# Four consecutive tokens per partition, one strict triangle product a batch, and another order of the mixer's steps

### What does this kernel compute?

```python
# layer 0 mixer; x is (8, 512, 256), already normalised
q, k, v = jnp.split(jnp.einsum('btd,ed->bte', rms_norm(x), w_qkv), 3, axis=-1)
w = jnp.exp(rms_norm(k))
kv = jnp.cumsum(w * v, axis=1)
y = jax.nn.sigmoid(rms_norm(q)) * kv / (jnp.cumsum(w, axis=1) + 1e-06)
u, g = jnp.split(jnp.einsum('bte,fe->btf', y, w_swiglu), 2, axis=-1)
s = x + jnp.einsum('btd,ed->bte', u * jax.nn.silu(g), w_out)
# layer 0 experts: each expert takes its 64 most probable tokens of each sequence
gate = jax.nn.silu(jnp.einsum('becd,edf->becf', expert_inputs, w1))
expert_out = jnp.einsum('becf,efd->becd', gate * jnp.einsum('becd,edf->becf', expert_inputs, w2), w3)
# layer 1: attention without a mask, and 8 experts of which each token takes 2
```

### Which lines change?

Every tile now holds token `4*p + t` on partition `p`, so a partition has four consecutive tokens. The sum over the tokens of one partition is made by three additions, and one product with a strict triangle gives what all partitions ahead add to it. The division adds this total to the running sums itself, and so has five operations where it had four. `order` is written out per expert: mixer steps stand after up steps only, 8 for each pair of experts. Divisions, exponentials and squares take other places on their engines. Loads and stores through `tiled` move four rows (4 KB) per partition in one piece, where they moved four pieces of 1 KB; the sorted rows `xs` keep the old form. The triangle constant is strict from the start, which spares layer 1's routing one operation.

```diff
-            nc.scalar.activation(k.logits[:], B[6][:], ACT.Copy).then_inc(lg_sb, 1)
+            nc.scalar.activation(k.logits[:].rearrange("e (p t) -> e t p", t=T), B[6][:].rearrange("e (t p) -> e t p", t=T), ACT.Copy).then_inc(lg_sb, 1)
...
-    mixing = [("qkv", 0, t) for t in range(T)]
-    for n in range(NB):
-        if n:
-            mixing += [("qkv", n, 3), ("turn", n - 1, 0), ("gates", n - 1, 0), ("gates", n - 1, 1), ("out", n - 1, 0)]
-        mixing += [("sum", n, t) for t in range(T)]
-        if n + 1 < NB:
-            mixing += [("qkv", n + 1, t) for t in range(3)]
-    mixing += [("turn", NB - 1, 0), ("gates", NB - 1, 0), ("gates", NB - 1, 1), ("out", NB - 1, 0)]
...
+    order = []
+    for e in range(E0):
+        now, n = e // 2, e // 2 + 1
+        beside = [[("gates", now, 0)], [("gates", now, 1)], [("out", now, 0)], []] if e % 2 else [[], [], [], [("turn", now, 0)]]
+        if e % 2 and n < NB:
+            beside[3] = [("sum", n, 0)] + [("qkv", n + 1, 0)] * (n + 1 < NB)
+        elif n < NB:
+            for f in range(3):
+                beside[f] = [("qkv", n, f + 1)]
+        for f in range(FC):
+            order += [("up", e, f)] + beside[f]
+        order += [("down", e, 0), ("down", e, 1)]
...
-            def sum_(n, t):
-                pe.wait_ge(kv_done, T * n + t + 1)
...
-                ins = nc.tensor.matmul(MIX[t % 2][:], k.upper[:], wkv[:, t, :], start=True, stop=t == 0)
-                if t:
-                    before = wkv[:, 0, :] if t == 1 else sums[:, t - 2, :]
-                    ins = nc.tensor.matmul(MIX[t % 2][:], k.ones[:], before, start=False, stop=True)
-                ins.then_inc(cum_ps, 1)
+            def sum_(n):
+                pe.wait_ge(sums_done, 3 * (n + 1))
+                pe.wait_ge(s0_done, n)
+                nc.tensor.matmul(MIX[0][:], k.strict[:], wkv[:, T - 1, :], start=True, stop=True).then_inc(cum_ps, 1)
...
-            for t in range(T):
-                sum_(0, t)
+            sum_(0)
             qkv_(1, 0)
             transpose_x(0)
-            qkv_(1, 1)
...
+            def prefix(n):
+                for t in range(1, T):
+                    pool.wait_ge(kv_done, T * n + t + 1)
+                    pool.wait_ge(sums_done, 3 * n + t - 1)
+                    nc.gpsimd.tensor_tensor(wkv[:, t, :], wkv[:, t - 1, :], wkv[:, t, :], ALU.add).then_inc(sums_done, 1)
...
-                own.step(nc.vector.scalar_tensor_tensor(den[:, t % 2, :], bank[:, 0:D], CUM_EPS, eq, ALU.add, ALU.mult))
-                own.wait()
-                own.step(nc.vector.scalar_tensor_tensor(rec[:, t % 2, :], bank[:, 0:D], CUM_EPS, den[:, t % 2, :], ALU.add, ALU.add))
+                own.step(nc.vector.scalar_tensor_tensor(den[:, t % 2, :], total[:, 0:D], CUM_EPS, wkv[:, t, 0:D], ALU.add, ALU.add))
+                if t == 0:
+                    dve.wait_ge(yT_ps, n)
+                own.step(nc.vector.tensor_tensor(y[:, t, :], total[:, D:2 * D], wkv[:, t, D:2 * D], ALU.add))
+                own.wait(1)
+                own.step(nc.vector.scalar_tensor_tensor(rec[:, t % 2, :], qkv[:, t, 0:D], 1.0, den[:, t % 2, :], ALU.add, ALU.mult))
                 own.wait()
                 own.step(nc.vector.reciprocal(den[:, t % 2, :], rec[:, t % 2, :]))
...
-                nc.vector.tensor_tensor(y[:, t, :], bank[:, D:2 * D], den[:, t % 2, :], ALU.mult).then_inc(y_done, 1)
+                nc.vector.tensor_tensor(y[:, t, :], y[:, t, :], den[:, t % 2, :], ALU.mult).then_inc(y_done, 1)
...
             keys_values(0)
-            for t in range(T):
-                divide(0, t)
+            for t in range(1, T):
+                dve.wait_ge(kv_done, t + 1)
+                dve.wait_ge(sums_done, t - 1)
+                nc.vector.tensor_tensor(wkv[:, t, :], wkv[:, t - 1, :], wkv[:, t, :], ALU.add).then_inc(sums_done, 1)
+            divide(0, 0)
             copy_qkv(1, 0)
+            divide(0, 1)
             low_x(0)
-            copy_qkv(1, 1)
...
+                    if i == 0 and a % 2 == 0:
+                        divide(a // 2, 3 if a else 2)
+                    if i == 1 and a == 0:
+                        divide(0, 3)
+                elif kind == "down":
+                    if next_batch(a):
+                        divide(next_batch(a), 1 + i)
+                    if i == 1 and batch_made(a):
+                        keys_values(batch_made(a))
+                    if i == 0 and a + 1 < E0:
                         low_x(a + 1)
...
-        return ap.rearrange("(b t p) d -> b p t d", t=t, p=P)
+        return ap.rearrange("(b p t) d -> b p t d", t=t, p=P)
+
+    def grouped(ap):
+        return ap.rearrange("(g t p) d -> g p t d", t=T, p=P)
```

More of the change, by code:

```diff
@@ L265, in layer0_mix_and_experts @@
     squares = sb("squares", [P, 2, D])
-    qkv, wkv, sums = sb("qkv", [P, T, 3 * D]), sb("wkv", [P, T, 2 * D]), sb("sums", [P, 2, 2 * D])
+    qkv, wkv = sb("qkv", [P, T, 3 * D]), sb("wkv", [P, T, 2 * D])
     den, rec, y = sb("den", [P, 2, D]), sb("rec", [P, 2, D]), sb("y", [P, T, D])
@@ L300, in layer0_mix_and_experts, with batch_made, next_batch @@
     wsw_raw = raw[2][:].rearrange("p (c f) d -> p c (f d)", c=DC)
-    mixing = [("qkv", 0, t) for t in range(T)]
-    for n in range(NB):
-        if n:
-            mixing += [("qkv", n, 3), ("turn", n - 1, 0), ("gates", n - 1, 0), ("gates", n - 1, 1), ("out", n - 1, 0)]
-        mixing += [("sum", n, t) for t in range(T)]
-        if n + 1 < NB:
-            mixing += [("qkv", n + 1, t) for t in range(3)]
-    mixing += [("turn", NB - 1, 0), ("gates", NB - 1, 0), ("gates", NB - 1, 1), ("out", NB - 1, 0)]
[L310 to L314, removed]
+    order = []
[10 more added lines that the diff above has]
+        order += [("down", e, 0), ("down", e, 1)]
+    def batch_made(e):
+        return e // 2 + 1 if e % 2 == 0 and e + 2 < E0 else 0
+    def next_batch(e):
+        return (e + 1) // 2 if e % 2 and e + 1 < E0 else 0
     with nc.Block() as block:
@@ L439, in _ @@
                 elif kind == "sum":
-                    sum_(a, i)
+                    sum_(a)
                 elif kind == "turn":
@@ L462, in squared, with exps_k @@
                     nc.scalar.activation(squares[:, i, :], qkv[:, t, i * D:(i + 1) * D], ACT.Square, accum_out=ssq[:, t, i:i + 1]).then_inc(ssq_done, 1)
-            def exps(n):
+            def exps_k(n):
                 act.wait_ge(scale_done, n + 1)
-                act.wait_ge(cum_ps, T * n)
-                act.wait_ge(sums_done, 2 * n)
+                act.wait_ge(cum_ps, n)
                 act.wait_ge(y_done, T * n)
@@ L470, in exps, with exps_q @@
                     nc.scalar.activation(wkv[:, t, 0:D], qkv[:, t, D:2 * D], ACT.Exp, scale=scale[:, t, 1:2]).then_inc(exp_done, 1)
+            def exps_q(n):
                 for t in range(T):
@@ L526, in _ @@
                 squared(0, i + 1)
-            exps(0)
-            squared(1, 0)
+            exps_k(0)
+            exps_q(0)
             high_x(0)
-            squared(1, 1)
             for kind, a, i in order:
-                if kind == "qkv":
-                    squared(a, i)
-                elif kind == "turn":
+                if kind == "turn":
                     copy_y(a)
@@ L542, in _ @@
                         high_w(i - 2, a + 1)
+                    if i == 3 and batch_made(a):
+                        squared(batch_made(a), 3)
                     expert_gate(a, i)
+                    if i < 3 and batch_made(a):
+                        squared(batch_made(a), i)
                     high_h(a, i)
                 elif kind == "down":
-                    if i == 0 and a % 2 and a + 1 < E0:
-                        exps((a + 1) // 2)
+                    if i == 0 and batch_made(a):
+                        exps_k(batch_made(a))
+                    if i == 1 and batch_made(a):
+                        exps_q(batch_made(a))
                     if i == 0 and a + 1 < E0:
@@ L611, in _ @@
             fetch(0)
-            partial(0)
             fetch(1)
@@ L617, in _ @@
                     factors(a)
-                elif kind == "down" and i == 0 and a % 2 and a + 1 < E0:
-                    partial((a + 1) // 2)
+                elif kind == "down" and i == 1 and batch_made(a):
+                    prefix(batch_made(a))
                 elif kind == "up" and i == 0:
@@ L634, in copy_qkv @@
                     dve.wait_ge(kv_done, T * n)
-                    dve.wait_ge(y_done, T * n)
+                if n:
+                    dve.wait_ge(y_done, T * (n - 1) + t + 1)
                 nc.vector.tensor_copy(qkv[:, t, 0:2 * D], QK[:])
@@ L639, in keys_values @@
             def keys_values(n):
-                dve.wait_ge(cum_ps, T * n)
-                dve.wait_ge(sums_done, 2 * n)
                 for t in range(T):
@@ L647, in divide @@
             def divide(n, t):
-                own = Steps(dve, den_steps, 3, T * n + t)
-                bank, eq = MIX[t % 2], qkv[:, t, 0:D]
```

(34 more changed lines are left out.)

### What did one profiled run look like?

The page is one execution under the profiler, slowest core; times in us unless marked ns, Lnnn a source line. Parts: engine busy times, 40 slices in busy tenths (PEclk is TensorE's granted clock), DMA queues, the critical chain, the costliest instruction groups (busy, mean ns, idle before and its releaser), DMA issues.

```text
span 1756.6 us, 26981 instructions
## 1 busy us (share of the span) xinstructions
PE 1572.0 (89%) x9510; PEld 1133.2 (65%) x9510; DVE 1165.9 (66%) x1839; ACT 920.6 (52%) x1427; POOL 752.8 (43%) x707
## 2 busy tenths in 40 slices
PE   6579999999999549954999999999999999999975
PEld 3257767867877426632677777777777777777631
DVE  5747567567567246747766666777777777777657
ACT  2335545545545223311555556767677767677645
POOL 6406335335434245412323223555656555555410
PEclk9899999999999968985999999999999999999976
DMA  6715536446334268855333344766676666667474
GB/s 218 239 37 116 149 96 141 125 96 144 73 80 101 24 209 284 297 192 135 108 101 113 104 125 134 197 164 184 167 183 172 176 180 177 186 165 198 104 195 153
DMA packets 218918, 265.38 MB, mean 151 GB/s; under 512 B 19616, under 2 KB 160416, under 8 KB 218784
## 3 DMA queue, kind: packets, MB, share of 16 engines
q1 hardware_dynamic: 191904, 227.92, 43.2%
q0 software_dynamic: 26880, 35.73, 11.4%
HBM read 174.30 MB, written 88.75 MB: 150 GB/s over the span
## 4 chain that ended last, share of the span: by engine, by line
PE 38%; SPq 4%; DVE 3%; DMA 2%; ACT 2%; issue 1%; POOL 0%; DVEq 0%; ACTq 0%
PE a_hidden_bank L93 16%; PE a_bank L93 8%; PE a_bank L1516 5%; PE a_max_bank L1485 5%; PE a_score_bank L1506 3%; DMA a_ka<-qk 2%; SPq L1308 2%; SPq L1312 1%; PE a_max_bank L1531 1%; PE a_bank L1523 1%; DVE a_w20lo L1822 1%; ACT a_xThi L1664 1%; DVE a_neg_max L1781 1%; ACT a_prob L1642 0%; DVE a_raw L1829 0%
## 5 line engine op out<-in xcount | busy, mean ns | idle before, releaser
L1642 ACT ACTIVATE a_prob<-a_score_bank 128x1024 f32<-128x1024 f32 x240 | 246.4, 1027 | 245.8 <-PE a_score_bank L1506 197.3
L1781 DVE TENSOR_REDUCE a_neg_max<-a_max_bank 128x2 f32<-128x1024 f32 x249 | 304.2, 1222 | 86.5 <-PE a_max_bank L1485 79.8
L1438 POOL DMA_INDIRECT fs<-a_y,a_token x80 | 126.8, 1584 | 184.8 <-ACT a_y L1690 161.5
L1485 PE MATMUL a_max_bank<-a_ka,a_qa 48*128 48x512 f32 x498 | 127.9, 510 | 21.5 <-DVE a_neg_max L1781 12.4
L1516 PE MATMUL a_bank<-a_prob,a_va 128*32 128x512 f32 x1024 | 145.1, 640 | 0.7 <-ACT a_prob L1642 0.6
L597 POOL DMA_INDIRECT f<-e_ye,c_slot_row x64 | 100.7, 1574 | 84.5 <-issue 64.5
L1804 DVE SCALAR_TENSOR_TENSOR a_tg<-a_tg,a_hidden_bank 128x512 f32<-128x512 f32 x112 | 76.8, 686 | 82.2 <-ACT a_tg L1652 82.2
L1506 PE MATMUL a_score_bank<-a_qa,a_ka 50*128 50x512 f32 x480 | 100.8, 416 | 4.5 <-ACT a_prob L1642 2.4
L697 DVE TENSOR_TENSOR e_h<-e_bank,e_sge 128x512 f32<-128x512 f32 x64 | 44.3, 692 | 89.1 <-ACT e_sge L503 84.5
L356 PE MATMUL e_bank<-m_wqkv,x_rows 128*128 128x512 f32 (+1 forms) x256 | 90.0, 495 | 10.4 <-DVE e_qkv L637 9.1
L1485 PEld LDWEIGHTS a_max_bank<-a_ka,a_qa 48*128 48x128 f32 x498 | 48.0, 189 | 67.7 <-DVE a_neg_max L1781 26.1
(11 more groups left out here) (351 smaller groups left out, 4786.3 us busy)
## 6 DMA issues: line engine op xcount, KB each, us to landing
a_raw<-in_W SPq DMA_DIRECT2D x120, 512.0 KB
e_raw<-in_w SPq DMA_DIRECT2D x48, 512.0 KB, 3.9
a_qa<-qk SPq DMA_DIRECT2D x192, 64.0 KB
a_ka<-qk SPq DMA_DIRECT2D x192, 64.0 KB
xs<-c_pad SPq DMA_DIRECT2D x20, 516.0 KB
a_xg<-xs SPq DMA_DIRECT2D x20, 516.0 KB, 4.8
qk<-p_hi SPq DMA_DIRECT2D x32, 256.0 KB, 5.8
qk<-p_lo SPq DMA_DIRECT2D x32, 256.0 KB, 5.5
```

Source lines behind the costliest of these rows:

```text
L1438: nc.gpsimd.indirect_dma_start(f_rows, bass.IndirectOffsetOnAxis(token[x % 4][:, t:t + 1], 0), y[:, t, :], None, compute_op=ALU.add).then_ ...
L1485: nc.tensor.matmul(max_bank(g, m)[:, s, :], qa[q][rows, p, t * P:(t + 1) * P], ka[q][rows, p, :], start=True, stop=True).then_inc(p1_ps, 1)
L1642: nc.scalar.activation(prob[j % 2][:, 2 * p:2 * p + 2, :], score_bank(g, u)[:], ACT.Exp, scale=float(D) ** -0.5).then_inc(p_done, 1)
L1781: nc.vector.tensor_reduce(neg_max[:, g % 2, :, T * p + t], max_bank(g, m)[:], AX.X, ALU.max, negate=True).then_inc(mx_done, 1)
```

### How fast was the old version?

| | before |
|---|---|
| time, median of 3 runs | 1764.38 us (1763.82 to 1764.56) |
| profiled execution, its own time | 1758.33 us |
| its span | 1756.6 us |
| granted TensorE clock, mean | 0.947 |
| TensorE busy | 1572.0 us (89%) |
| VectorE busy | 1165.9 us (66%) |
| ScalarE busy | 920.6 us (52%) |
| GpSimd busy | 752.8 us (43%) |
| moved by DMA | 265.38 MB, mean 151 GB/s |

### What was predicted before the run?

The prediction took TensorE to bound the dense stretch of mixer and experts (busy 279.00 of 290 us). Its terms, -36.5 - 7 + 8 - 6 - 4, summed to about -46 us, so 1718 us, between 1702 and 1740.

### What happened to the run time?

The kernel now needs 0.9% less time.

| | before | after |
|---|---|---|
| median, device time | 1764.41 us (1763.82 to 1764.56) | 1747.48 us (1745.82 to 1748.23) |
| ratio | | 0.991, 95% interval 0.9898 to 0.9922 |
| profiled execution, its own time | 1758.33 us | 1748.23 us |
| its span | 1756.6 us | 1746.5 us |
| granted TensorE clock | 0.947 | 0.945 |

The kernel is 16.9 us faster, where 46 us had been forecast. The profiled execution of before was 6 us under the kernel's median, so the two traces stand only 10 us apart. What hides the rest is layer 1, whose code is nearly the same: from the routing's product to the end it took 969.0 us in the trace of before and 974.5 us in that of after, and between 969.0 and 976.7 us in all nine traces of this case. Up to that product the two traces stand 15.6 us apart.

What follows compares the result with a forecast made beforehand.

Steps and rivals of the forecast that it cites:

- What leaves TensorE there leaves the time: Dense stretch of mixer and experts: TensorE bounds, so 42 removed products of 0.87 us in seven batches save 36.5 us.
- fit by the idle share: One more VectorE operation per division (32) and one more GpSimd addition per batch fit into those engines' idle time.
- +8 us for the wait for heTlo: Even experts, only transposes left between last up and down product: the wait, 8.6 us in all, may double, +8 us.
- The start-up, 7 us: First batch, ahead of the first expert: six products go, one projection moves behind, three VectorE adds come: about 7 us less.
- Fillers for the first and last expert, 6 us: First and last expert, which had no fillers before, now get them: 6 us less.
- Shorter transfers, 4 us: Loads at the starts of stages: 4 KB instead of 1 KB a descriptor shortens TensorE's waits, a guessed 4 us less.
- The way to the slower side: Up and down steps: 96 waits 0.6 us longer behind divisions and exponentials, +58 us, about 1776 us; chance of slower 0.03.

### Why the forecast of 1718 us was wrong

The main cause of the outcome: TensorE gave up 48 products worth 41.8 us (0.87 us each), and the kernel gained only 16.9 us, because in the stretch where 42 of them stood TensorE then waited for VectorE, which was busy there for 86% of the time before and 92% after. Each pair of experts has four divisions there, each with a reciprocal of 1.75 us. With the reciprocal alone replaced by a multiplication by a constant of the same shape (0.29 us), the kernel after took 1710.4 us instead of 1747.5, and the distance to the kernel before, treated alike (1747.9 us), was 37.5 us instead of 16.9. So 20.6 of the 29 us that the forecast gain of 46 us lacked stand behind the reciprocals. The rest is about the size of two small terms that brought nothing, 6 us for fillers and 4 us for transfers.

Point by point, with the traces of before and after:

- **"What leaves TensorE there leaves the time": 36.5 us for seven batches. This step failed.** It rested on a window of 290 us in which VectorE was busy for 178 us, and on the condition that TensorE stays fed. In each pair, 64.06 us long before, VectorE was busy for 21.5 us of the 25.0 us with the sums and divisions, and for half of the rest. TensorE's work in a pair fell by 5.5 us (62.31 to 56.85), about as forecast (six products, 5.2 us), but its waits rose from 1.7 to 5.15 us, and a pair takes 62.00 us: 2.06 us less. With the waits the granted clock fell too, from 1.00 to 0.97 in two of the six pairs from the second to the seventh, which took 63.30 and 62.37 us, so these six gave 10.6 us, where their 36 products (31.3 us) should have left the time. That a part of the products covered waits for VectorE even before was shown by leaving three of seven out of the old kernel: 6 us gained of 20.9.
- **The additions "fit by the idle share", and +8 us for the wait for heTlo** (the low part of the expert's hidden values, which the down step needs). **The first failed, the second came to half.** That wait grew at the place named, from 8.6 to 12.6 us in all. But two waits that the forecast did not have are larger: 2.12 us ahead of the first up product of every even expert, for the split of its input behind a division, and 1.83 us ahead of the third projection, behind the last division. With the heTlo wait the new waits are 3.4 us a pair, 24 us in seven, three times the 8 us. The one operation more in each division did not fit either: without it the kernel took 1741.7 us, so 32 operations of 0.42 us cost about 6 us.
- **The start-up, 7 us.** The first expert began at 92.43 instead of 98.09 us, 5.7 us earlier. But TensorE had then idled for 4.07 us, and its first up step ran at a granted clock of 0.50, the lower of its two levels (1.2 and 2.4 GHz), for 5.26 us instead of 2.9. So 2.4 of the 5.7 us were given back at once, and the term brought 3.3 us, less than half.
- **Fillers for the first and last expert, 6 us. Failed.** The first pair became 3.0 us longer (62.5 to 65.6), of which 2.4 us are the slow up step just named, and the last 1.2 us shorter, although four products had gone from it. The first expert's steps have projections between them now, but also the first batch's two last divisions. And the second to last expert, which has no projections left beside it, lost its cover and waited 1.47, 2.33 and 1.41 us ahead of its up products; the last pair's mean granted clock was 0.94, where it had been 1.00.
- **Shorter transfers, 4 us. Failed.** With the other placing of tokens alone the kernel took 1765.1 us, a ratio of 0.9999 to before. The first loads of 512 KB landed 0.3 us sooner (4.5 instead of 4.8 us), and the longest wait of TensorE at the start of layer 1 stayed at 28.1 instead of 28.5 us.
- **The way to the slower side**, divisions and exponentials ahead of the split of the next expert's input in engines that work in order, was named rightly as to the divisions; none of the three waits of a pair stands behind the exponentials. It came together with the other new waits at about 3.4 us a pair, where 12 steps of 0.6 us (7.2 us) had been assumed.

So the sum by the traces, to the end of the last expert, is -5.7 (start) +3.0 (first pair) -10.6 (six pairs) -1.2 (last pair) = -14.5 us, where the forecast had -42 for the same stretch. Up to layer 1's routing the traces show 1.1 us more. The other 1.3 us of the measured 16.9 can't be placed: from the routing on the two traces differ by 5.5 us the other way, and nine traces of this case differ there by up to 7.7 us, whatever was changed.

A reader of the profile could have seen it. The Trainium skill says in "Perfetto Trace Analysis", section Optimization Strategy, that a kernel can have several regimes and that the most-contended engine may change between them. This trace agrees: inside one pair VectorE is at 92% for 22.4 us and at 56% for 39.6 us. The cost of a reciprocal was in the trace of before too, 32 of 1.75 us against 0.42 us for the other operations of the same 128x256 shape. The Trainium skill's page "VectorE: DVE Perf Modes", section First, the fixed hardware budget, describes the reciprocal as an iterative divide in hardware with a repeat count of 8; the runs show its duration and not that mechanism.

It was also tried whether one piece of work in a better place would have saved the gain. With the split of the next expert's input ahead of the division, the wait of 2.12 us vanished and the kernel took 1747.3 us, no less: the waits came back at the next two steps. And with the new sum in the old order of steps the kernel took 1790.3 us, slower than before by 26 us, since GpSimd's three additions (4.26 us) then stood right ahead of the product, a wait of 2.4 to 2.8 us, beside the waits for VectorE, and the granted clock fell in seven of the eight pairs (8 us in the six from the second to the seventh). So the new order is a part of the gain and not what spoiled it. That the clock falls because of the waits is not shown by a run of its own; in the pairs from the second to the seventh it fell in the kernels with the longer waits alone, and in the kernel after with the cheap multiplication it stayed at 1.00 there. A division spread over the stretch where VectorE is at 56%, or made by another engine, was not tried.

### What carries over to other kernels?

Before work is taken off the busiest engine, cut the trace into the stretches that repeat and look at the second engine in the stretch where that work stands: if it is near full there, the stretch can't get shorter than its work there, however idle it is on average. Price the long operations in it by their own rows; here one reciprocal was as long as four other operations. When a wait moves instead of shrinking as one piece of work is put elsewhere, look at the amount of work: here less work in that stretch helped (5.8 us for 32 short operations) and another place did not. And look at the granted clock pair by pair, since a kernel that waits more may also run slower in between.

### What did the runs show of the hardware?

- A reciprocal of 128x256 fp32 takes 1.75 us on VectorE in all 32 instances, four times the 0.42 us of an addition or multiplication of two such inputs; a multiplication of one such input by a constant took 0.29 us. The Trainium skill, "VectorE: DVE Perf Modes", section The TRN2 errata, has the formula (N + 151) / 0.96 ns for an fp32 addition, which gives 0.69 us for 512 columns and, as an estimate from it, 0.42 us for 256; the trace agrees with both (0.69 and 0.42 us).
- Whether loads and stores of 512 KB move in pieces of 1 KB or of 4 KB hardly matters here: 4.8 against 4.5 us to land for the first loads, and a ratio of 0.9999 (0.9981 to 1.0016) for the whole kernel with 16% fewer packets (184231 instead of 218918).
- After an idle time of 4.07 us TensorE's twelve up products ran at a granted clock of 0.50 (1.2 GHz) and took 5.26 us; one pair later, after 2.12 us, the same products took 2.8 us at a granted clock of 1.00. In two of the next five pairs the clock fell within this step after the same 2.12 us of idle time (to a mean of 0.67 and 0.65), and the step took 4.1 and 4.2 us. Before, with no wait longer than 0.8 us in these pairs, it did not fall in any of them.
